# One program instead of two: tokens normalised ahead of and beside batch 0's projections, expert choice in pieces inside batch 0, rows gathered by token number

## The chip, the cores and the metric

The kernel runs on one core of a Trainium2 chip. The metric is the device time of one execution in microseconds, the median of three runs; the profile is of one further execution. PE is TensorE, ACT ScalarE, DVE VectorE, POOL GpSimd, SP the engine whose queue issues most transfers.

## What is computed

The input x is 16 batches x 512 tokens x 128 channels. The output is x + attention(xn) + expert(xn), with xn the layer norm of x:

```
xn = _layernorm(x)
# attention, 16 heads of 8 channels, causal
scores = sips_alpha[0] * tanh((q @ k.T) / sips_beta[0])
       + lam * hamming                       # from tanh(xn @ hex_w.T), 6 codes
       + lat                                 # from tanh(xn @ q6_w.T), mixed per head
out = softmax(where(causal, scores, -inf)) @ v @ out_w.T
# one expert of 8 for each token, 128 -> 512 -> 128
expert_idx = argmax(xn @ Wr.T + br)
y = relu(xn @ W1[e].T + b1[e]) @ W2[e].T + b2[e]     # e = expert_idx of the token
```

## The kernel before

There are two programs, one behind the other with a meeting of all engines between them.

**`setup`** loads x into `z` (64 tiles of 128 tokens), transposes the weights on PE, works out the small parameters on DVE (up to `flag`, which says whether the scores need a shift; here they do not, and the branches `general` are not taken), and normalises all tokens in loops over pairs of batches: DVE takes the statistics (`token_stats`, L361), `half_stats` turns them into mean and 1/root for 32 tiles at a time, DVE writes `xn` (L392), PE transposes it (L341), ACT copies it to `xT` (L276), SP stores it to DRAM as `xn_transposed` (`xt_d`, L224), PE multiplies it with the router's weights (L347) and DVE adds the bias and stores the logits (L399).

**`layer`** begins by reading back the first two batches (`load_x`), computes for batch 0 codes, mixed, q, k, v on PE in this order (`PROLOGUE`), splits q, k and mixed into bf16 parts on DVE (four operations of 512 columns each: L920, L922, L929, L931), sends the parts to DRAM and reads them back as stacks `QS`, `RK`, `LK` by way of SP. Behind these splits DVE runs `route()` (L1059 to L1099) in one piece: the argmax as a one-hot table of 64 tiles x 8 experts, two matmuls for the ranks inside a tile and the totals of tiles, a scan over the tiles, the position of each token among 72 slots of 128 rows (`posu`), and the expert of each slot (`etile`).

Then come 16 batches x 20 steps. A step is one chunk of 1024 score columns: PE fills `raw` (L642), ACT takes tanh in place (L864), PE adds the linear part (L653), ACT writes exp to `S` (L873). PE works two chunks ahead (`add_lin_and_fill`). Five steps make four heads: POOL masks `S` (L1164, L1167, L1175), PE weighs V with it into the PSUM bank `pv` (L703), DVE copies that out (`take_values`, L995), PE transposes it (L728), DVE divides (`take_outputs`, L1002). Beside this a table gives each step its jobs. A job is a piece of PE work into bank `misc` ("m") or `pv` ("p"), which DVE must take before PE may write the next job of that bank: `ATTN_JOBS` (the next batch's projections), `MERGE_JOBS`, `W_JOBS` in batches 0 and 1 (eight jobs `w0` to `w7` each, that transpose the experts' weights, stored to DRAM), and `F_JOBS` in batches 2 to 13 (`fxA`, `fxB`: transposes of 3 x 128 sorted rows; `h`, `y`: the experts' two layers). Every engine runs its own list in order.

In batches 0 and 1 DVE also normalises all 64 tiles a second time, 32 a batch, with the token's number in column 128 (`normalise`, L1016, L1018), and POOL scatters each tile to its place in `x_sorted` with one indirect DMA (`scatter`, L1180). At the start of batch 2 POOL waits for all of them (`xs_done`); only then SP may read the first sorted rows (`load_rows`, L1308) into `xin`. The results go back to the tokens' places with indirect DMAs (`send`, L1189).

## Time and profile before

| | us |
|---|---|
| median of 3 runs (905.19 to 910.76) | 909.26 |
| the profiled execution | 907.45 |
| its span, first to last instruction | 905.5 |
| first tanh of batch 0 | 128.44 |
| PE, ACT, DVE, POOL busy in the span | 723.0, 659.4, 487.6, 301.8 |

The span falls into a head without score work (0 to 128.44), batches 0 and 1, batches 2 to 13 with expert work, and the last two. The rows further down cut the span at the first tanh of a batch.

### The profile page before, as it was taken

Reading aid. Unit: us, or ns where it says so; the run is one execution under the profiler, and the core shown is the slowest. Engines: PE = TensorE matmul, PEld = TensorE weight load, DVE = VectorE, ACT = ScalarE, POOL = GpSimd, SP = SyncE. Lnnn points to the kernel's source line nnn. Section 1 sums busy time; section 2 is a strip of 40 time slices with the busy share of each in tenths; the row PEclk is TensorE's granted clock in tenths of the full one; section 3 lists DMA queues with packets and bytes.
Section 4 is the critical chain, followed back from the end, with each engine's and each line's share of the span. In section 5 each row is a group of like instructions: output and inputs, shape, how many; then the busy total and the mean of one; then the engine's idle time right before and its main releaser. Section 6 shows DMA issues by size and latency. Waiting matters only on the chain.

```text
span 905.5 us, 18488 instructions
## 1 busy us (share of the span) xinstructions
PE 723.0 (80%) x6294; PEld 409.8 (45%) x6294; DVE 487.6 (54%) x1305; ACT 659.4 (73%) x679; POOL 301.8 (33%) x351
## 2 busy tenths in 40 slices
PE   0379436677589898989898989899998989897666
PEld 0268113223155554646464646454555545553222
DVE  2763587567364645455555555555555554545152
ACT  0112028767579887888888887889898979899993
POOL 8000007777624242323232323333232413232221
PEclk9999999999899999999999999999999999999897
DMA  8642548757567777667676757585867577634582
GB/s 212 225 159 93 149 109 228 228 175 208 160 140 208 174 196 185 181 182 202 171 200 172 204 161 196 159 198 170 194 184 191 173 174 205 164 112 109 100 243 82
DMA packets 107584, 157.98 MB, mean 174 GB/s; under 512 B 13406, under 2 KB 74744, under 8 KB 104952
## 3 DMA queue, kind: packets, MB, share of 16 engines
q1 hardware_dynamic: 99464, 140.87, 59.1%
q0 software_dynamic: 4352, 8.95, 2.9%
q10 hardware_dynamic: 3664, 6.87, 2.2%
q8 instruction: 53, 0.87, 0.4%
q14 instruction: 51, 0.42, 0.1%
HBM read 106.85 MB, written 48.75 MB: 172 GB/s over the span
## 4 chain that ended last, share of the span: by engine, by line
PE 49%; DVE 14%; ACT 7%; issue 3%; POOL 0%; DMA 0%; ACTq 0%; POOLq 0%
PE pv L703 15%; PE raw L653 8%; ACT S L873 5%; PE misc L790 5%; PE pv L783 4%; PE pv L728 4%; DVE oT L995 3%; DVE rest L922 3%; DVE hid L983 3%; PE misc L733 2%; PE raw L642 2%; ACT raw L864 2%; PE pv L790 2%; PE misc L768 2%; PE pv L748 1%
## 5 line engine op out<-in xcount | busy, mean ns | idle before, releaser
L873 ACT ACTIVATE S<-raw,par 128x1024 f32<-128x1024 f32 x320 | 355.5, 1111 | 118.0 <-PE raw L653 117.5
L864 ACT ACTIVATE raw<-raw 128x1024 f32<-128x1024 f32 x320 | 325.9, 1019 | 33.6 <-PE raw L642 33.6
L653 PE MATMUL raw<-QS,LK 63*128 63x512 bf16 (+3 forms) x1024 | 199.4, 306 | 37.2 <-ACT S L873 36.1
L642 PE MATMUL raw<-QS,RK 64*128 64x512 bf16 (+3 forms) x1024 | 200.0, 307 | 13.6 <-DMA RK<-k_parts 13.6
L703 PE MATMUL pv<-S,V 128*9 128x512 f32 (+3 forms) x2048 | 174.8, 461 | 27.9 <-DVE hid L983 10.6
L1164 POOL TENSOR_SCALAR_AFFINE_SELECT S<-S 128x512 f32<-128x512 f32 x64 | 40.5, 633 | 332.2 <-ACT S L873 332.0
L653 PEld LDWEIGHTS raw<-QS,LK 63*128 63x128 f16 x1024 | 72.6, 95 | 162.3 <-ACT S L873 98.1
L995 DVE COPY oT<-pv 128x512 f32<-128x512 f32 x64 | 44.3, 692 | 137.5 <-PE pv L703 137.5
L1189 POOL DMA_INDIRECT y_by_token<-ysb,idt x72 | 69.6, 966 | 86.8 <-DVE ysb L990 75.0
L703 PEld LDWEIGHTS pv<-S,V 128*9 128x9 f32 x2048 | 44.7, 91 | 89.4 <-issue 68.6
L642 PEld LDWEIGHTS raw<-QS,RK 64*128 64x128 bf16 x1024 | 73.4, 96 | 17.4 <-DMA RK<-k_parts 14.5
L1167 POOL TENSOR_SCALAR_AFFINE_SELECT S<-S 128x1024 f32<-128x1024 f32 x64 | 70.6, 1103 | 0.0
L983 DVE TENSOR_SCALAR hid<-pv,w 128x128 f32<-128x128 f32 x192 | 54.1, 344 | 28.7 <-PE pv L783 28.2
L783 PE MATMUL pv<-xsT,w 128*128 128x128 f32 x384 | 55.3, 287 | 14.7 <-DVE hid L983 12.6
L790 PE MATMUL misc<-w,hid 128*128 128x128 f32 x480 | 65.8, 280 | 0.0
L790 PEld LDWEIGHTS misc<-w,hid 128*128 128x128 f32 x480 | 58.2, 191 | 3.3 <-DVE ysb L990 2.5
L783 PEld LDWEIGHTS pv<-xsT,w 128*128 128x128 f32 x384 | 46.5, 191 | 26.2 <-DVE hid L983 18.5
L1175 POOL TENSOR_SCALAR_AFFINE_SELECT S<-S 128x512 f32<-128x512 f32 x64 | 41.6, 650 | 31.5 <-ACT S L873 31.4
L728 PE MATMUL pv<-ident,oT 128*128 128x128 f32 x256 | 42.0, 287 | 12.5 <-DVE oT L995 12.1
L728 PEld LDWEIGHTS pv<-ident,oT 128*128 128x128 f32 x256 | 26.8, 140 | 37.2 <-DVE oT L995 36.0
L276 ACT COPY xT<-raw 128x512 f32<-128x512 f32 x16 | 9.3, 586 | 38.3 <-PE raw L341 28.5
L1002 DVE RECIPROCAL rec<-pv 128x16 f32<-128x16 f32 x64 | 16.5, 258 | 35.6 <-PE pv L728 35.3
(200 smaller groups left out, 884.5 us busy)
## 6 DMA issues: line engine op xcount, KB each, us to landing
w<-w_transposed_b SPq DMA_DIRECT2D x72, 320.0 KB, 4.8
w<-w_transposed_b SPq DMA_DIRECT2D x72, 258.0 KB, 3.8
QS<-q_parts SPq DMA_DIRECT2D x48, 256.0 KB
RK<-k_parts SPq DMA_DIRECT2D x48, 256.0 KB
QS<-a_parts SPq DMA_DIRECT2D x16, 480.0 KB, 5.0
QS<-ah_parts SPq DMA_DIRECT2D x16, 480.0 KB, 7.5
q_parts<-partsQ SPq DMA_DIRECT2D x16, 384.0 KB, 2.6
k_parts<-partsK SPq DMA_DIRECT2D x16, 384.0 KB, 3.2
```

What stands on the lines that cost most here:

```text
L642: m = mm(raw[n % NBUF][:, col:col + T - qs], RK[b % 2][:, h, kt * P:(kt + 1) * P], QS[b % 2][0:RK_ROWS, h, qs:T], start=col // T not in ba ...
L653: yield mm(raw[n % NBUF][:, col:col + T - qs], LK[b % 2][LIN0:ROWS, kt * P:(kt + 1) * P], QS[b % 2][LIN0:ROWS, h, qs:T], start=False, stop ...
L703: m = mm(pv[j * HP:j * HP + HD + 1, qs:T], V1[b % 2][:, kt, q * QH + j, :], S[:, Q % 2, cc, col:col + T - qs], start=(kt == 0), stop=(kt = ...
L728: m = nc.tensor.transpose(pv[:, t * P:(t + 1) * P], oT[:, t * P:(t + 1) * P], ident[:])
L783: m = mm(ps[:, c * P:(c + 1) * P], w1[i][:, c * P:(c + 1) * P], xsT[:, i, 0:P], start=True, stop=True)
L790: m = mm(ps[:, 0:P], hid[i][:, c, :], w2[i][:, c * P:(c + 1) * P], start=(c == 0), stop=(c == FC - 1))
L864: nc.scalar.activation(x, x, ACT.Tanh).then_inc(t_done, 1)
L873: nc.scalar.activation(S[:, Q % 2, c, :], raw[n % NBUF][:], ACT.Exp, scale=par[:, 0:1]).then_inc(e_done, 1)
L983: m = v.tensor_scalar(hid[i][:, c, :], ps[:, c * P:(c + 1) * P], w1[i][:, F + c:F + c + 1], 0.0, ALU.add, ALU.max)
L995: v.tensor_copy(oT[:], pv[:]).then_inc(oT_ok, 1)
L1167: gp.affine_select(out=x, in_=x, compare_op=ALU.is_ge, fill=0.0, base=0, pattern=[[0, QH], [0, 2], [1, P]], channel_multiplier=-1).then_in ...
L1189: gp.indirect_dma_start(out=y_d, out_offset=bass.IndirectOffsetOnAxis(ap=idt[:, k % 2, i:i + 1], axis=0), in_=ysb[:, i, 0:D], in_offset=No ...
```

## The change

- `setup` and `layer` become one program with no meeting between. Loops are written out. x is loaded in five transfers (`X_LOADS`), all at the head of SP's queue; the small weights move to ACT's queue. The rows of zeros and the zero rows of `QS` are written by DMA from a table that DVE clears.
- `xn` is written by POOL (`normalise(b)`, four `tensor_scalar` of 128x128 a batch) in three groups of 2, 6 and 8 batches (`X_GROUPS`), each as soon as its statistics are there. ACT copies the transposes and issues two stores a batch: `xn_transposed` and the new `xn_by_token`. The transposes of batches 0 and 1 stay in SBUF (`xTr`). PE computes the logits of four batches at once in four column groups.
- Batch 0's projections come in the order q, k, codes, mixed, v, with `turn_x` of batches 2 and 3 between them.
- Of the expert choice only `route_pick` (L865 to L870) stays ahead of batch 0. The rank and total matmuls are jobs of step 1, the scan, tiles, positions and slots are spread over steps 1 to 10 of batch 0.
- Normalising a second time and the scatters are gone. Instead DVE writes one-hot tables (`hot_rows`, eight calls at the steps in `HOT_STEPS`), PE multiplies them in four jobs `s0` to `s3` of 16 matmuls, and `token_ids` gives the token number of every slot's row. POOL then gathers the rows of a group from `xn_by_token` with three indirect DMAs (`gather`), at step 16 for the next batch's `fxA` and at step 3 for `fxB`. The transfers from `x_sorted` leave SP's queue.

```diff
+X_LOADS = ((0, 2), (2, 5), (5, 8), (8, 12), (12, 16))
+X_GROUPS = ((0, 2), (2, 8), (8, 16))
+NXT, NXN = 6, 5
+HOT = 8
...
+R_JOBS = {0: [(1, "p", "rank"), (1, "m", "tot"), (13, "m", "s0"), (17, "m", "s1")], 1: [(2, "m", "s2"), (9, "m", "s3")]}
+HOT_STEPS = {(0, 11): (0, 0), (0, 12): (0, 1), (0, 14): (1, 0), (0, 15): (1, 1), (0, 18): (2, 0), (0, 19): (2, 1),
+             (1, 5): (3, 0), (1, 7): (3, 1)}
+IDS_STEP = (1, 10)
...
+GATHER_A, GATHER_B = 16, 3
...
-            for name in PROLOGUE:
-                job(-1, name)
-            pe.wait_ge(oh_ok, 1)
-            oh = scratch["ohb"].rearrange("p t e -> p (t e)")
-            mm(pv[:, 0:T], scratch["tri"], oh, start=True, stop=True).then_inc(rank_full, 1)
-            mm(raw[1][:, 0:T], scratch["onesb"], oh, start=True, stop=True).then_inc(rank_full, 1)
...
+            def turn_x(b):
+
+                pe.wait_ge(xn_ok, b + 1)
+                if b >= 2 * NBUF:
+                    pe.wait_ge(xnT_ok, b - 2 * NBUF + 1)
+                for t in range(TT):
+                    m = nc.tensor.transpose(turn[b % (2 * NBUF)][:, t * P:(t + 1) * P], xn[b % NXN][:, t, :], ident[:])
+                m.then_inc(xnT_full, 1)
+
+            def logits(r):
+
+                pe.wait_ge(xnT_ok, 4 * r + 4)
+                if r > 0:
+                    pe.wait_ge(gq_ok, r)
+                for j in range(4):
+                    m = mm(pv[j * HP:(j + 1) * HP, :], wrT[:], x_turned(4 * r + j), start=True, stop=True)
+                m.then_inc(gq_full, 1)
+                pe.wait_ge(gq_ok, r + 1)
+                if r > 0:
+                    pe.wait_ge(lg_out, r)
+                turn_tiles(misc, lambda t: lgT[:, t * P:(t + 1) * P]).then_inc(gt_full, 1)
+
...
+            turn_x(0)
+            turn_x(1)
+            pe.wait_ge(weights_ok, 1)
+            pe.wait_ge(flag_ok, 1)
+            job(-1, "q")
+            turn_x(2)
+            job(-1, "k")
+            turn_x(3)
+            job(-1, "codes")
+            pe.wait_ge(mix_in, 16)
+            job(-1, "mixed")
+            job(-1, "v")
+            for b in range(4, 8):
+                turn_x(b)
+            pe.wait_ge(b1_ok, 1)
+            pe.wait_ge(used["m"], len(PROLOGUE))
+            logits(0)
+            logits(1)
+            for r in (2, 3):
+                for b in range(4 * r, 4 * r + 4):
+                    turn_x(b)
+                logits(r)
+            pe.wait_ge(lg_out, 4)
             with general(pe):
                 maxima(0, len(PROLOGUE))
+            pe.wait_ge(rows_clear, 16 * 6)
+            pe.wait_ge(ones_in, 32)
             fill_raw(0)
-            pe.wait_ge(rank_read, 1)
             fill_raw(1)
 
...
+            def turned(b):
+
+                act.wait_ge(xnT_full, b + 1)
+                if b >= 2 + NXT:
+                    act.wait_ge(xt_sent[(b - 2) % NXT], (b - 2) // NXT * 16)
+                    act.wait_ge(gq_full, (b - NXT) // 4 + 1)
+                nc.scalar.copy(x_turned(b), turn[b % (2 * NBUF)]).then_inc(xnT_ok, 1)
+                if b >= 2:
+                    act.wait_ge(xnT_ok, b + 1)
+                    act.dma_start(xt_d[b], xT[(b - 2) % NXT]).then_inc(xt_sent[(b - 2) % NXT], 16)
+                act.wait_ge(xn_ok, b + 1)
+                act.dma_start(xn_d[b * T:(b + 1) * T, :].rearrange("(t p) d -> p t d", p=P), xn[b % NXN]).then_inc(xn_sent[b % NXN], 16)
+
+            def logits_turned(r):
+                act.wait_ge(gq_full, r + 1)
+                if r > 0:
+                    act.wait_ge(gt_full, r)
+                nc.scalar.copy(lgT, pv[:]).then_inc(gq_ok, 1)
...
+            def hot_rows(r, half):
+
+                link, tiles = route_link, slice((2 * r + half) * HOT, (2 * r + half + 1) * HOT)
+                if r > 0:
+                    bank, n = TURN[(r - 1) // 2, f"s{r - 1}"]
+                    dve.wait_ge(full[bank], n + 1)
+                ids, numbers = hot_id[half][:, :, 0:NSLOT], hot_id[half][:, :, NSLOT:2 * NSLOT]
+
+                def along(x, n):
+                    return x[:, tiles].rearrange("p (t a) -> p t a", a=1).to_broadcast([P, HOT, n])
+
+                v.tensor_tensor(hot_lo[half], along(lo, P), lanes[:].rearrange("p (a n) -> p a n", a=1).to_broadcast([P, HOT, P]),
+                                ALU.is_equal)
+                link(v.tensor_tensor(ids, along(slot_n, NSLOT),
+                                     slots[:].rearrange("p (a n) -> p a n", a=1).to_broadcast([P, HOT, NSLOT]), ALU.is_equal))
+                link(v.tensor_tensor(numbers, ids, along(tiles_n, NSLOT), ALU.mult))
+                v.tensor_scalar(ids, ids, p1[:], None, ALU.mult).then_inc(hot_ok, 1)
...
-                if b < 2:
-                    for tile in share(NTOK // 2, i):
-                        normalise(b * (NTOK // 2) + tile)
+                if b == 0 and i in (1, 2, 4):
+                    route_scan({1: 1, 2: 2, 4: 4}[i], {1: 0, 2: 1, 4: 0}[i])
+                if b == 0 and i == 5:
+                    route_scan(8, 1)
+                    route_scan(16, 0)
+                if b == 0 and i == 6:
+                    route_scan(32, 1)
+                    route_tiles()
+                if b == 0 and i == 8:
+                    route_positions()
+                if b == 0 and i == 10:
+                    route_slots()
+                if (b, i) in HOT_STEPS:
+                    hot_rows(*HOT_STEPS[b, i])
+                if (b, i) == IDS_STEP:
+                    dve.wait_ge(tables_ok, 1)
+                    token_ids()
...
+            def normalise(b):
+
+                if b >= NXN:
+                    pool.wait_ge(xnT_full, b - NXN + 1)
+                    pool.wait_ge(xn_sent[b % NXN], b // NXN * 16)
+                for t in range(TT):
+                    tile = b * TT + t
+                    m = gp.tensor_scalar(xn[b % NXN][:, t, :], z[:, tile, :], mean[:, tile:tile + 1], rstd[:, tile:tile + 1],
+                                         ALU.subtract, ALU.mult)
+                m.then_inc(xn_ok, 1)
+
+            for k, (b0, b1_) in enumerate(X_GROUPS):
+                pool.wait_ge(rstd_ok, k + 1)
+                for b in range(b0, b1_):
+                    normalise(b)
...
-            def scatter(tile):
-                pool.wait_ge(xs_ok, tile + 1)
-                gp.indirect_dma_start(out=xs_d, out_offset=bass.IndirectOffsetOnAxis(ap=posu[:, tile:tile + 1], axis=0),
-                                      in_=xs[tile % NXS], in_offset=None).then_inc(xs_sent[tile % NXS], 16)
+            def gather(b, name):
+
+                k = group(b, name)
+                if k == 0:
+                    pool.wait_ge(ids_ok, 1)
+                else:
+                    before = (b, "fxA") if name == "fxB" else (b - 1, "fxB")
+                    bank, n = TURN[before]
+                    pool.wait_ge(used[bank], n + 1)
+                for i in range(FG):
+                    gp.indirect_dma_start(out=xin[:, i, :], out_offset=None, in_=xn_d,
+                                          in_offset=bass.IndirectOffsetOnAxis(ap=gidx[:, k * FG + i:k * FG + i + 1], axis=0)
+                                          ).then_inc(fx_in, 16)
...
+                if i == GATHER_A and b + 1 < B and kind_of(b + 1) == "ffn":
+                    gather(b + 1, "fxA")
+                if i == GATHER_B and kind_of(b) == "ffn":
+                    gather(b, "fxB")```

Three places show how work moves.

DVE before, behind batch 0's projections (`V_0` is v's copy; all rows with `S` are `route()`, whose tables lie in `S`):

```order
L956 COPY V_0<-misc 128x64x8
L1059 TENSOR_REDUCE S<-S 128x64
L1060 TENSOR_TENSOR S<-S 128x512
L1061 TENSOR_TENSOR S<-S 128x512
L1062 TENSOR_REDUCE S<-S 128x64
L1063 TENSOR_TENSOR S<-S 128x512
L1064 CAST S<-S 128x512
L1066 COPY S<-raw 128x512
```

DVE in the changed kernel, batch 0, steps 11 to 13 (`hid<-misc` 128x512 are the copies of jobs w5 and w6; the rows at L929 to L934 are `hot_rows`; L792 takes `s0`):

```order
L784 COPY hid<-misc 128x512
L929 TENSOR_TENSOR hid<-lo,lanes 128x1024
L931 TENSOR_TENSOR w_2<-slot_n,slots 128x8x72
L933 TENSOR_TENSOR w_2<-w_2,tiles_n 128x8x72
L934 TENSOR_SCALAR w_2<-w_2,p 128x8x72
L812 COPY oT<-pv 128x512
L929 TENSOR_TENSOR w_2<-lo,lanes 128x1024
L931 TENSOR_TENSOR rows<-slot_n,slots 128x8x72
L933 TENSOR_TENSOR rows<-rows,tiles_n 128x8x72
L934 TENSOR_SCALAR rows<-rows,p 128x8x72
L819 RECIPROCAL rec<-pv 128x16
L821 TENSOR_TENSOR at<-pv,rec 128x4x32
```

Where small normalising operations stood between the takes of a step, whole tables of 1024 and 576 columns stand now, ahead of `oT` and of w6's copy.

PE in the changed kernel, the same steps (step 13 begins with L400; L405 is w6, L460 the job `s0`):

```order
L400 MATMUL pv<-ident,oT 128x128 x4
L405 MATMUL misc<-ident,w_1 128x128 x4
L460 MATMUL misc<-w_2,hid 128x144 x8
L460 MATMUL misc<-rows,w_2 128x144 x8
L325 MATMUL raw<-QS,LK 128x256
L314 MATMUL raw<-QS,RK 128x512
```

Between w6 and the score work of step 14 there now stands a second job on the bank `misc`.

PE before, from the end of the first program to the first score matmul (L752 codes, L756 mixed, L748 q, L750 k, L759 v, L820 and L821 rank and totals):

```order
L752 MATMUL misc<-xTr,hexT 128x512
L756 MATMUL misc<-ht,mixS 128x512
L748 MATMUL misc<-xTr,wqkvT 128x512
L750 MATMUL misc<-xTr,wqkvT 128x512
L759 MATMUL misc<-wqkvT,xTr 128x128 x4
L820 MATMUL pv<-S 128x512
L821 MATMUL raw<-S 128x512
```

PE in the changed kernel, the first part of the head (L507 are the transposes of `turn_x`, four a batch; L422 q, L424 k, L426 codes, L430 mixed, L433 v; L516 and L405 are `logits(0)`):

```order
L507 MATMUL raw<-ident,S 128x128 x8
L422 MATMUL misc<-xTr,wqkvT 128x512
L507 MATMUL raw<-ident,S 128x128 x4
L424 MATMUL misc<-xTr,wqkvT 128x512
L507 MATMUL raw<-ident,hid 128x128 x4
L426 MATMUL misc<-xTr,hexT 128x512
L430 MATMUL misc<-ht,mixS 128x512
L433 MATMUL misc<-wqkvT,xTr 128x128 x4
L507 MATMUL raw<-ident,hid 128x128 x4
L507 MATMUL raw<-ident,S 128x128 x12
L516 MATMUL pv<-xTr,wrT 32x512 x2
L516 MATMUL pv<-S,wrT 32x512 x2
```

The projections stand among the transposes of the first eight batches; those of the last eight and the other three calls of `logits` follow, and the first score matmul is behind all of them.

## Rows read from the trace of the kernel before

**Rows 1.** Windows by batch; engine: us busy (x instructions); then clock, DMA share, GB/s.

```profile
128.40:179.40 51.00, 34.64 (x281) 14.61 (x278) 32.67 (x91) 39.08 (x41) 32.67 (x36) 0.97 0.73 201
179.40:233.60 54.20, 39.07 (x332) 17.17 (x332) 37.12 (x102) 40.32 (x42) 40.23 (x45) 0.91 0.65 180
233.60:288.40 54.80, 43.55 (x390) 24.34 (x391) 26.99 (x72) 40.44 (x43) 18.66 (x22) 0.94 0.67 179
288.40:334.90 46.50, 42.95 (x404) 25.24 (x403) 25.33 (x66) 40.35 (x42) 15.09 (x18) 1.00 0.71 186
805.20:847.60 42.40, 33.67 (x315) 14.75 (x313) 16.41 (x32) 39.81 (x43) 11.22 (x14) 0.96 0.50 117
```

**Rows 2.** Timeline of PE, the head: start, us, line, tiles, count, [idle before].

```profile
22.16 0.87 PE L321 MATMUL misc<-ident,wqkv 128*128 128x128 f32 x3 [22.16 <-DMA b<-in_L_ffn_b_dram]
...
39.10 2.14 PE L341 MATMUL raw<-ident,xn 128*128 128x128 f32 x8 [6.63 <-DVE xn L392]
...
102.24 2.07 PE L750 MATMUL misc<-xTr,wqkvT 128*128 128x512 f32 x2 [1.61 <-DVE rest L922]
...
127.37 1.89 PE L642 MATMUL raw<-QS,RK 64*128 64x512 bf16 x6 [13.56 <-DMA RK<-k_parts]
```

**Rows 3.** Timeline of ACT and its DMA queue, the head.

```profile
1.32 0.44 ACTq L243 DMA_DIRECT2D plog<-in_L_attn_sips_beta_dram  x1
...
40.45 0.58 ACT L276 COPY xT<-raw 128x512 f32<-128x512 f32 x1 [3.83 <-PE raw L341]
...
94.28 0.59 ACT L880 ACTIVATE ht<-misc 64x512 f32<-64x512 f32 x1 [3.46 <-PE misc L752]
128.44 1.93 ACT L864 ACTIVATE raw<-raw 128x1024 f32<-128x1024 f32 x2 [33.57 <-PE raw L642]
```

**Rows 4.** Timeline of DVE, the head.

```profile
9.32 1.94 DVE L361 BATCH_NORM_STATS2 stats<-z  x8 [9.32 <-DMA z<-in_L_attn_x_dram]
...
25.31 0.29 DVE L410 COPY wqkvT<-misc 128x128 f32<-128x128 f32 x1
...
33.06 0.14 DVE L463 TENSOR_SCALAR flag<-plog 1x1 int32<-1x1 f32 x1
33.24 0.21 DVE L370 TENSOR_TENSOR norm_mean_sq<-stats 128x32 f32<-128x32 f32 x1
...
37.94 2.14 DVE L392 TENSOR_SCALAR xn<-z,mean,rstd 128x128 f32<-128x128 f32 x8
...
97.09 0.69 DVE L920 CAST partsA<-misc 128x512 bf16<-128x512 f32 x1 [7.37 <-PE misc L756]
...
99.00 0.69 DVE L931 TENSOR_TENSOR partsA<-rest,partsA 128x512 bf16<-128x512 f32 x1
...
108.69 0.67 DVE L1059 TENSOR_REDUCE S<-S 128x64 f32<-128x512 f32 x1
...
115.77 0.17 DVE L1073 COPY S<-S 128x8 f32<-128x8 f32 x1
...
124.68 0.69 DVE L1089 TENSOR_TENSOR S<-S 128x512 f32<-128x512 f32 x1
```

**Rows 5.** Timeline of POOL, the head.

```profile
5.22 0.28 POOL L300 TENSOR_SCALAR_AFFINE_SELECT ident<-ident 128x128 f32<-128x128 f32 x1 [0.23 <-POOL ident L299]
```

**Rows 6.** DMA issues from 0 to 95 us: count, KB each, median us to landing.

```profile
z<-in_L_attn_x_dram SPq DMA_DIRECT2D x4, 0.5 KB, 11.7
...
mix<-mix_over_alpha ACTq DMA_DIRECT2D x1, 2.2 KB, 1.4
```

**Rows 7.** Groups by shape, batch 0, DVE: busy, mean ns, idle before.

```profile
L929 DVE CAST partsQ<-rest 128x512 bf16<-128x512 f32 x1 | 2.0, 1979 | 0.0
...
L1096 DVE TENSOR_TENSOR S<-S 128x576 f32<-128x576 f32 x1 | 0.8, 757 | 0.0
...
L929 DVE CAST partsK<-rest 128x512 bf16<-128x512 f32 x1 | 0.4, 427 | 0.0
```

**Rows 8.** The same for POOL.

```profile
L1180 POOL DMA_INDIRECT x_sorted<-xin,posu x9 | 8.8, 980 | 49.2 <-DVE xin L1018 47.5 <-issue 1.4 <-DVE xsT L1018 0.3
...
L1167 POOL TENSOR_SCALAR_AFFINE_SELECT S<-S 128x1024 f32<-128x1024 f32 x3 | 3.3, 1106 | 0.0
```

**Rows 9.** Waits in batch 2: who for whom, us, times, longest.

```profile
PE misc L733 <- DMA xin<-x_sorted: 5.5, 1, 5.5
```

**Rows 10.** Groups by shape, batch 3, POOL.

```profile
L1164 POOL TENSOR_SCALAR_AFFINE_SELECT S<-S 128x512 f32<-128x512 f32 x4 | 2.5, 631 | 21.9 <-ACT S L873 21.9
```

**Rows 11.** The page's groups over the whole span: busy, mean ns.

```profile
L703 PE MATMUL pv<-S,V 128*9 128x512 f32 (+3 forms) x2048 | 174.8, 461 | 27.9 <-DVE hid L983 10.6
```

882 lines of the change are left out of this document (406 added, 476 removed).

## The prediction

> **What bounds it now.** I read the windows cut at the first tanh of each batch, then the timelines of the head, then the waits. Batch 3, an ordinary batch with expert work, takes 46.5 us with PE busy 43.0 of them: PE bounds it. Batch 14, without jobs of the experts, takes 42.4 with ACT at 39.8: ACT is the floor, 20 steps of 2.12 [rows 1]. Batches 0 to 2 take 51.0, 54.2 and 54.8. In the first two PE is busy only 34.6 and 39.1, ACT 39 and 40; DVE stands at 32.7 and 37.1, POOL at 32.7 and 40.2, in short pieces between which masks and takes arrive late [rows 1]. The head is 128.44 us without score work [rows 3]. PE does its first matmul at 22.16, held by a transfer, its first transpose of xn at 39.10, and before its first score matmul it waits 13.56 for `RK` [rows 2]. So three things are to be priced: the head, batches 0 and 1, batch 2.
>
> **The head.** The old order is a chain: weights (22.2), parameters (to 33.2), 16 batches through DVE, PE, ACT and SP (37.9 to about 89), projections and splits (to 108), `route()` (108.7 to 128.2) beside which the stacks come in. In the new one everything on PE is still in order: the first fill stands behind 16 `turn_x` and four `logits`. I walk along it.
> - Weights: twelve issues on ACT's queue, 0.44 each [rows 3], are out at about 6.5. They no longer stand behind two 1 MB quarters of z in SP's queue. A lone small store lands after 1.4, a quarter of z after 11.7 [rows 6]: bounds 8 and 18. I take 11, nearer the lone one since the queues differ.
> - Parameters: from `wqkvT` at 25.31 to `flag` at 33.20 are 7.9 [rows 4], all still there, with five inverse-root operations of 0.23 (1.2) in between: 12 to 21. The statistics of batches 0 and 1 lie in the wait ahead.
> - DVE then does 24 statistics of 0.24 (1.94 for 8), 8 variance operations of about 0.22, the q split and an inverse root: 5.8 + 1.8 + 2.6 + 1.2 = 11.4, to 32.4. A split is 97.09 to 99.69, 2.6 [rows 4]. PE's transposes of batches 0 and 1 and q lie beside it.
> - Only now is batch 2 normalised: POOL 4 x 0.3 (a 128x128 select takes 0.28 [rows 5]), four transposes 1.05 (half of 2.14), k 2.07, transposes 1.05, codes 2.07, tanh 0.6, mixed 2.07, two operations of its split 1.4, v 2.07 [rows 2, 3, 4]: 13.6, to 46.
> - ACT paces batches 4 to 7: copy 0.58, a wait on it 0.2, two issues at 0.44 to 0.5 make 1.8 a batch [rows 3]; 47 + 7.2 = 54.2. Two `logits`: copy 0.6, transposes 1.05, matmuls 1.1, copy 0.6: 57.6. The four matmuls of 512 columns go to four column groups, as the 2048 of L703 do, whose 461 ns each add up to 5.4 times the 174.8 us in which they ran [rows 11]; if they ran one after the other (2.07 each), each call would be some 7 longer, on the path three times. Root with its table 1.5, inverse root 1.2, POOL 1.2, transposes 1.05: 62.5.
> - Batches 8 to 15 at 1.8, one copy of logits: 77.5. Last `logits` and bias 3.5, fill 1.0: 82. Some 20 handovers of 0.2 that I have not listed: **86**.
> So the head loses 42.4 us. q, k and mixed are split by 46 and the stacks read back long before 86, so the 13.56 does not come back; `route_pick` (4 us) hides behind the first two fills and tanh.
>
> Unknown is the price of POOL's `tensor_scalar`: nothing like it runs there. Below stands the select's 0.28; the farthest row is 1.1 for 1024 columns [rows 8]. At 1.1 a batch costs 4.4 and paces the last eight, 8 x 2.6 = 21 more. I take 0.3, the same number of columns. The Trainium skill speaks against the move: GPSIMD Engine Reference, section "3.1 Elementwise — side-by-side cycle accounting", has VectorE about twice as fast. As a mechanism here: twice DVE's 2.14/8 [rows 4] is 0.54, a batch 2.2 instead of ACT's 1.8, 3 us over eight batches and 1 in the two lead-ins: 864. I give that 0.1 of the chance, inside the forecast's 0.62.
>
> **Batches 0 and 1.** Removed: 32 normalisings and copies a batch on DVE and 32 scatters on POOL, 0.98 each with 0.3 between [rows 8]: 41 of POOL's 51 and 54 us with the masks. Added on DVE in batch 0, from the same code's rows: scan and tiles 115.77 to 124.68 = 8.9, positions 5 x 0.72 = 3.6 [rows 4], slots 4 x 0.2 + 2 x 0.76 + 0.2 = 2.5, rank, tot and a copy 1.8. A `hot_rows` call: 576 columns cost 0.757 [rows 7] and 512 cost 0.69 [rows 4], so 1024 cost 1.2; 1.2 + 0.76 + 0.76 + about 0.45 with gaps = 3.3 (a lower bound of 2.6 if the 16-bit output is quicker, an upper of 3.6).
> What makes this bite is a meeting point. In step 13 two jobs use `misc`: PE cannot write `s0` before DVE has copied w6, and DVE comes to w6 only after everything listed for steps 0 to 12. Up to there: splits of k, mixed, q 7.8, codes 1.1, v 0.6, w0 to w6 4.2, values and outputs 2.4, rank and tot 1.8, scan and tiles 8.9, positions 3.6, slots 2.5, two `hot_rows` 6.6: 39.5. DVE starts when PE's k is there, 3.9 after the first tanh (2.0 for tanh, PE's step, 2.07), and loses about 1 in step 1, which has the same double job. So `s0` goes at 44.5 at the earliest, where steps of 2.12 would be at 30. Behind it 1.3 for 16 matmuls and 5.5 steps of 2.12: batch 0 takes about **57.5**. In batch 1 `s2` (step 2) and `s3` (step 9) are such points too: DVE comes with 1 us of arrears and has to do, up to w4 in step 9, splits of k and mixed and the first half of q 6.6, codes and v 1.7, w0 to w4 3.0, values and outputs 2.4, merge and proj 1.3, `s2` 0.3, two `hot_rows` 6.6: 22. 3.9 + 1 + 22, then 1.3 and 9.5 steps: 48.3. Together 106 against 105.2: **+0.8**. The gain from the scatters is spent on the tables. Bounds: 96, if DVE's arrears were nearly absorbed by PE's lead of two steps; 114 with the calls at 3.6 and a DVE idle in front of every double job.
>
> **Batch 2.** The 5.5 wait for the first sorted rows [rows 9] goes: the gather for `fxA` is issued in step 16 of batch 1, after `token_ids` in step 10, with five steps to land. The last eight scatters go as well. I take batch 3's 46.5 plus 1 for a stretch at the lower clock (0.94 here, 1.00 there [rows 1]): 47.5 for 54.8, **-7.3**.
>
> **Batches 2 to 15.** POOL gets six gathers a batch, some 7.7 us on an engine that waits 21.9 us for exp [rows 10]. They stand behind the mask of step 15 (or 0) and end before that of step 19 (or 4). Their rows are wanted five and eight steps later. DVE loses two tiny operations; one of its casts may run beside a gather. Beside the old scatters such a cast took 1.98, where its peer took 0.43 [rows 7]. The Trainium skill (SBUF — State Buffer, "Who interferes with whom") says that a cast of this kind and GpSimd shut each other out; the trace agrees by those two numbers. I charge **+1** for all batches. PE bounds them, so DVE's 0.6 brings nothing.
>
> **Sum.** 905.5 - 42.4 + 0.8 - 7.3 + 1 = 857.6 of span, with the 1.95 around it 859.6. The profiled execution of before, 907.45, is 1.8 under its median. I predict 860.
>
> **Rivals.**
> - Head slow: POOL at 0.6 to 1.1 a tile, weights at 18, or the logits matmuls one after the other. +10 to +25: 870 to 885. For it: no row shows that operation; against: the select's 0.28.
> - DVE's arrears absorbed: batches 0 and 1 together 96: 850. For it: batch 14's DVE idles 26 of 42 us [rows 1]; against: the double jobs.
> - It does not do what its title says: nothing of the normalising runs beside a score step, for the fill is last in PE's order. I hold this for certain, and it is in the sum. Taken further, if the second half of the head also waited for stores (1 to 2 us a batch on the ring of five), the start would be at 100: 874; in the first rival's chance.
> - Slower than before: the gathers. If each triple (3 x 1.28 = 3.8) stood in front of a mask with PE waiting, 7.7 a batch over 12 batches is 92: 952. It decides from 4.7 us a batch on (57/12). Against it is POOL's 21.9 of waiting.
>
> **Chances.** Forecast (845 to 869) 0.62; absorbed 0.12; head slow 0.21; gathers 0.02; something near no change 0.03. About 1% is what a measurement of this kernel can tell from none. Faster by more 0.95, within 0.03, slower 0.02. The range 843 to 884 leaves out the ends of both rivals.
>
> **What would show it.** First tanh near 86, with PE's first matmul near 11 and `flag` near 21; POOL's normalising near 0.3 a tile; ACT's copies from batch 8 on 1.8 apart. In batch 0 a stall of PE before `s0`, DVE busy above 45 of 57. Batch 2 without a wait for `xin`. Batches 3 to 13 within 0.5 of 46.6. The forecast is wrong if the first tanh is beyond 95, or batches 0 and 1 differ from 106 by more than 8.

## The result and the profile after

The changed kernel takes 899.1 us (median of 9 runs, 897.39 to 901.17), the kernel before 905.5 (9 runs, 903.85 to 910.76). The ratio is 0.9919 with a 95% interval of 0.9895 to 0.9943: a gain of 0.8%. The prediction was 860, with a range of 843 to 884. Its profiled execution has a span of 898.2 us, against the 905.5 of before and the 857.6 of the forecast's sum.

Where those 40.6 us lie is read from the first tanh of each batch on ScalarE (the same cuts as in [rows 1]):

| stretch | before | forecast | after | after - forecast |
|---|---|---|---|---|
| head, to the first tanh | 128.44 | 86 | 98.97 | +13.0 |
| batches 0 and 1 | 105.20 | 106 | 124.11 | +18.1 |
| batch 2 | 54.74 | 47.5 | 46.62 | -0.9 |
| batches 3 to 13 | 516.85 | +1 (all batches from 2 on) | 525.84 | +8.0 |
| batch 14 | 42.33 | 42.3 | 44.96 | +2.6 |
| batch 15 and the end | 57.92 | 57.9 | 57.65 | -0.3 |

The windows of the changed kernel, cut at the same places (the head, batches 0, 1, 2, 3, 4, 14; columns as in [rows 1], the first number pair is the stretch and its length):

```profile
0.00:99.00 99.00, 40.12 (x144) 20.85 (x145) 42.67 (x166) 19.80 (x32) 54.74 (x85) 0.82 0.75 196
99.00:162.20 63.20, 44.33 (x314) 19.96 (x312) 49.52 (x91) 39.46 (x40) 9.54 (x9) 0.75 0.47 135
162.20:223.10 60.90, 44.02 (x364) 20.01 (x364) 36.24 (x59) 40.57 (x43) 15.42 (x15) 0.86 0.48 129
223.10:269.70 46.60, 41.14 (x390) 23.69 (x391) 24.82 (x60) 40.29 (x42) 19.14 (x22) 1.00 0.72 197
269.70:318.00 48.30, 44.17 (x405) 25.50 (x404) 25.32 (x62) 40.42 (x43) 21.11 (x24) 0.96 0.69 179
318.00:365.00 47.00, 42.86 (x405) 25.17 (x404) 25.33 (x62) 40.44 (x43) 21.10 (x24) 1.00 0.69 185
795.50:840.50 45.00, 36.09 (x315) 15.15 (x313) 16.38 (x32) 40.01 (x42) 11.25 (x14) 0.89 0.46 110
```

Three things stand out. POOL is busy 54.7 of the 99 us of the head. In batches 0 and 1, DVE has 49.5 and 36.2 us of work where it had 32.7 and 37.1 [rows 1], and PE's clock is 0.75 and 0.86 where it was 0.97 and 0.91. From batch 3 on, a batch takes 47.0 instead of 46.5, and every second one 48.3 at a clock of 0.96.

**The head.** The page's group of POOL's normalising in the changed kernel (busy, mean ns, idle before):

```profile
L1161 POOL TENSOR_SCALAR S<-z,mean,rstd 128x128 f32<-128x128 f32 x40 | 32.0, 812 | 20.2 <-DVE rstd L987 20.2
```

A tile costs 812 ns, where the same operation is 0.27 on DVE [rows 4] and I had assumed 0.3 on POOL. In the last eight batches POOL writes its 32 tiles without a gap from 65.79 to 90.60, 0.78 from start to start, so 3.1 us a batch. The timeline of ACT at the end of the head shows the pace (start, us, then the operation, with the idle time before it in brackets):

```profile
88.71 0.59 ACT L647 COPY S<-raw 128x512 f32<-128x512 f32 x1 [1.87 <-PE raw L507]
89.33 0.34 ACTq L650 DMA_DIRECT2D xn_transposed<-S  x1
89.70 0.45 ACTq L652 DMA_DIRECT2D xn_by_token<-hid  x1
91.81 0.58 ACT L647 COPY S<-raw 128x512 f32<-128x512 f32 x1 [2.51 <-PE raw L507]
...
98.97 1.01 ACT L607 ACTIVATE raw<-raw 128x1024 f32<-128x1024 f32 x1 [2.27 <-PE raw L314]
```

The copies of the last two batches are 3.1 apart; ACT's copy and two issues fill only about half of that.

**Batches 0 and 1.** Timeline of DVE in batch 0 (its first tanh is at 98.97), around the first product of the one-hot tables:

```profile
138.54 0.68 DVE L784 COPY hid<-misc 128x512 f32<-128x512 f32 x1
139.15 1.21 DVE L929 TENSOR_TENSOR hid<-lo,lanes 128x1024 bf16<-128x1024 f32 x1
140.28 0.75 DVE L931 TENSOR_TENSOR w<-slot_n,slots 128x576 bf16<-128x576 f32 x1
141.06 0.76 DVE L933 TENSOR_TENSOR w<-w,tiles_n 128x576 bf16<-128x576 bf16 x1
141.85 0.62 DVE L934 TENSOR_SCALAR w<-w,p 128x576 bf16<-128x576 bf16 x1
...
146.78 0.68 DVE L784 COPY hid<-misc 128x512 f32<-128x512 f32 x1
149.66 0.31 DVE L792 COPY idacc<-misc 128x144 f32<-128x144 f32 x1 [2.20 <-PE misc L460]
```

The first four rows behind the copy are one call of `hot_rows`, 3.3 us as forecast. The copy of w6, which frees the bank for `s0`, ends at 147.46, 48.5 us behind the first tanh, where I had 44.5. Who waits for whom, in batches 0 and 1 of the changed kernel, first PE and then DVE (us in total, times, longest):

```profile
PE raw L325 <- ACT S L619: 11.1, 12, 1.3
PE misc L460 <- DVE hid L784: 5.8, 3, 3.3
PE pv L375 <- DVE rest L737: 4.3, 2, 2.3
...
DVE oT L812 <- PE pv L375: 11.8, 5, 5.2
DVE hid L784 <- PE misc L405: 8.1, 6, 2.2
```

PE's waits for what DVE has to do add up to 21.3 us in these two batches, and to 6.1 in the kernel without tables further down. DVE waits for PE in turn, but that is idle time of an engine that has some to spare: without tables its two kinds of waits shown here are even 21.7.

**Batches 3 to 13.** Two rows of ACT in batch 5 (its tanh of steps 7 and 8):

```profile
380.91 1.02 ACT L607 ACTIVATE raw<-raw 128x1024 f32<-128x1024 f32 x1
...
384.07 1.02 ACT L607 ACTIVATE raw<-raw 128x1024 f32<-128x1024 f32 x1
```

From tanh to tanh they are 3.16 apart, in each ordinary batch; in the kernel before that step takes 2.75. The other nineteen steps agree to 0.02, but for step 8 of every second batch. DVE, then POOL, just ahead of it:

```profile
378.15 1.23 DVE L744 CAST partsA<-rest 128x512 bf16<-128x512 f32 x1
...
375.71 1.09 POOL L1200 DMA_INDIRECT rows<-xn_by_token,gidx  x1 [0.30 <-issue]
376.81 0.65 POOL L1176 TENSOR_SCALAR_AFFINE_SELECT S<-S 128x512 f32<-128x512 f32 x1
377.40 1.11 POOL L1179 TENSOR_SCALAR_AFFINE_SELECT S<-S 128x1024 f32<-128x1024 f32 x1
378.45 0.64 POOL L1187 TENSOR_SCALAR_AFFINE_SELECT S<-S 128x512 f32<-128x512 f32 x1
```

The cast of the second part of the mixed split takes 1.23. The gathers end at 376.80, the three masks stand behind them, and two of them fall on the cast. In the kernel before, one mask falls on it (batch 5, DVE, then POOL):

```profile
396.25 0.82 DVE L929 CAST partsA<-rest 128x512 bf16<-128x512 f32 x1
...
396.15 0.64 POOL L1175 TENSOR_SCALAR_AFFINE_SELECT S<-S 128x512 f32<-128x512 f32 x1 [0.33 <-ACT S L873]
```

A stretch at the lower clock, 3.4 us long, comes in addition. Two of its six windows in batches 3 to 13:

```profile
288.10:291.50 3.40, 2.87 (x13) 0.88 (x14) 0.27 (x2) 1.71 (x2) 0.00 (x0) 0.50 0.90 234
383.60:387.00 3.40, 3.10 (x15) 1.04 (x17) 0.17 (x2) 1.48 (x2) 0.00 (x0) 0.51 0.82 213
```

The granted clock is 0.50, the 1.2 GHz of its two levels. The stretch begins 18.4 us into the batch, behind the long wait of step 7, and costs 1.5 us in step 8. Before the change it is at the same place in batches 4, 8 and 12, now in 3, 5, 7, 9, 11 and 13.

### The profile page after: what moved, and what is told of

Read it like the earlier page. It is cut to its first block, busy times and chain, and to the rows that moved or that the text cites. A ratio compares the mean times of both kernels' runs of the same rounds, so it can differ in the third digit from the quotient of the medians.

```text
span 898.2 us, 17781 instructions
## 1 busy us (share of the span) xinstructions
PE 723.3 (81%) x6278; PEld 393.6 (44%) x6278; DVE 470.6 (52%) x1111; ACT 665.4 (74%) x686; POOL 352.8 (39%) x421
## 4 chain that ended last, share of the span: by engine, by line
PE 56%; DVE 20%; ACT 10%; issue 7%; POOL 5%; DMA 1%; ACTq 0%; POOLq 0%; DVEq 0%
PE pv L375 17%; PE raw L325 10%; ACT S L619 7%; PE misc L475 5%; PE pv L468 4%; PE pv L400 4%; PE misc L405 3%; DVE rest L737 3%; POOL S L1161 3%; DVE oT L812 3%; PE raw L314 3%; DVE hid L800 3%; ACT raw L607 3%; POOL hid L1161 2%; PE pv L424 2%
## 5 line engine op out<-in xcount | busy, mean ns | idle before, releaser
L619 ACT ACTIVATE S<-raw,par 128x1024 f32<-128x1024 f32 x320 | 355.6, 1111 | 138.6 <-PE raw L325 138.3
L607 ACT ACTIVATE raw<-raw 128x1024 f32<-128x1024 f32 x320 | 325.9, 1019 | 2.3 <-PE raw L314 2.3
L325 PE MATMUL raw<-QS,LK 63*128 63x512 bf16 (+3 forms) x1024 | 203.9, 311 | 35.5 <-ACT S L619 35.2
L314 PE MATMUL raw<-QS,RK 64*128 64x512 bf16 (+3 forms) x1024 | 204.4, 313 | 1.7 <-issue 1.7
L375 PE MATMUL pv<-S,V 128*9 128x512 f32 (+3 forms) x2048 | 179.0, 469 | 19.2 <-DVE hid L800 10.6
L1176 POOL TENSOR_SCALAR_AFFINE_SELECT S<-S 128x512 f32<-128x512 f32 x64 | 42.8, 668 | 355.7 <-ACT S L619 355.5
L325 PEld LDWEIGHTS raw<-QS,LK 63*128 63x128 f16 x1024 | 73.4, 96 | 164.3 <-ACT S L619 104.6
L812 DVE COPY oT<-pv 128x512 f32<-128x512 f32 x64 | 44.2, 691 | 139.3 <-PE pv L375 139.2
L1209 POOL DMA_INDIRECT y_by_token<-rows,idt x72 | 71.3, 990 | 55.5 <-DVE rows L807 40.8
L1200 POOL DMA_INDIRECT rows<-xn_by_token,gidx x72 | 71.2, 989 | 51.1 <-DVE rows L786 32.9
L375 PEld LDWEIGHTS pv<-S,V 128*9 128x9 f32 x2048 | 44.5, 91 | 81.4 <-issue 78.6
L314 PEld LDWEIGHTS raw<-QS,RK 64*128 64x128 bf16 x1024 | 74.5, 97 | 4.6 <-issue 2.8
L1179 POOL TENSOR_SCALAR_AFFINE_SELECT S<-S 128x1024 f32<-128x1024 f32 x64 | 73.0, 1141 | 0.0
L468 PE MATMUL pv<-rows,w 128*128 128x128 f32 x384 | 55.2, 287 | 19.7 <-DVE hid L800 17.6
L468 PEld LDWEIGHTS pv<-rows,w 128*128 128x128 f32 x384 | 46.5, 191 | 31.2 <-DVE hid L800 23.5
L1187 POOL TENSOR_SCALAR_AFFINE_SELECT S<-S 128x512 f32<-128x512 f32 x64 | 43.4, 678 | 35.8 <-ACT S L619 35.8
L400 PE MATMUL pv<-ident,oT 128*128 128x128 f32 x256 | 42.0, 286 | 16.0 <-DVE oT L812 16.0
L400 PEld LDWEIGHTS pv<-ident,oT 128*128 128x128 f32 x256 | 26.8, 140 | 40.6 <-DVE oT L812 39.4
L1161 POOL TENSOR_SCALAR S<-z,mean,rstd 128x128 f32<-128x128 f32 x40 | 32.0, 812 | 20.2 <-DVE rstd L987 20.2
```

Of the source, the lines that this page charges most:

```text
L314: m = mm(raw[n % NBUF][:, col:col + T - qs], RK[b % 2][:, h, kt * P:(kt + 1) * P], QS[b % 2][0:RK_ROWS, h, qs:T], start=col // T not in ba ...
L325: yield mm(raw[n % NBUF][:, col:col + T - qs], LK[b % 2][LIN0:ROWS, kt * P:(kt + 1) * P], QS[b % 2][LIN0:ROWS, h, qs:T], start=False, stop ...
L375: m = mm(pv[j * HP:j * HP + HD + 1, qs:T], V1[b % 2][:, kt, q * QH + j, :], S[:, Q % 2, cc, col:col + T - qs], start=(kt == 0), stop=(kt = ...
L400: m = nc.tensor.transpose(pv[:, t * P:(t + 1) * P], oT[:, t * P:(t + 1) * P], ident[:])
L468: m = mm(ps[:, c * P:(c + 1) * P], w1[i][:, c * P:(c + 1) * P], xsT[:, i, 0:P], start=True, stop=True)
L607: nc.scalar.activation(x, x, ACT.Tanh).then_inc(t_done, 1)
```

## The experiments

Each begins from the changed kernel. Stage times are read from the first tanh of each batch, in the profiled execution. In the rounds of the experiments the kernel before took 906.4 to 907.4 (medians) where it took 905.5 with the changed kernel's 899.1, so a median set against 899.1 is good to some 2 us. A and B are the theory and the rival of the expectation. `no_tables`, `no_hot` and `no_products` take the numbers of the tokens as constants, so other rows are gathered and the output is not the reference's.

**norm_dve.** The last eight batches are normalised on DVE; the biases of the logits stand between them.

```diff
-            for r in range(4):
-                add_bias(r)
+            add_bias(0)
+            add_bias(1)
+            dve.wait_ge(rstd_ok, 3)
+            dve.wait_ge(xn_ok, 8)
+            for b in range(8, 13):
+                normalise(b)
+            add_bias(2)
+            for b in range(13, 16):
+                normalise(b)
+            add_bias(3)
...
-            for k, (b0, b1_) in enumerate(X_GROUPS):
+            for k, (b0, b1_) in enumerate(X_GROUPS[0:2]):
```

> The changed kernel with the last eight batches normalised on VectorE (0.27 us a tile in the kernel before) in place of GpSimd (0.81 us a tile in the changed kernel); nothing else moves. Theory A (GpSimd's price per tile paces the last eight batches, 3.1 us each): they fall to the 1.8 of ScalarE's copy and two issues, 8 x 1.3 = 10.4 less, and one or two lead-in tiles less; first tanh at 98.97 - 10.4 - 2 = 86 to 89. Rival B (TensorE's transposes at half clock, 1.11 a batch, with their handovers, or the stores behind the ring of five, pace it just as much): first tanh at 95 to 99. By A the kernel takes 887 to 890, by B 895 to 899.

890.72 us, ratio to before 0.982 (0.9784 to 0.9856). First tanh at 91.62, 7.35 earlier. ACT's copies on this kernel's timeline:

```profile
74.36 0.58 ACT L647 COPY S<-raw 128x512 f32<-128x512 f32 x1 [1.57 <-issue]
...
79.64 0.58 ACT L647 COPY S<-raw 128x512 f32<-128x512 f32 x1 [2.06 <-PE raw L507]
...
81.31 0.58 ACT L647 COPY S<-raw 128x512 f32<-128x512 f32 x1 [1.08 <-PE raw L507]
...
82.88 0.58 ACT L647 COPY S<-raw 128x512 f32<-128x512 f32 x1 [0.99 <-PE raw L507]
```

The last two are 1.57 apart, where A said 1.8, though PE's four transposes still take 1.07 at a granted clock of 0.50. POOL's price was the pace. Only 7.35 of the expected 10 to 13 come, because of the gap between the fourth and the fifth of the last eight copies (the first two rows), in which the chain of `logits` runs (last copy of a group, matmuls, copy of the logits, transposes). It is 5.3 us long here (74.36 to 79.64) and in the changed kernel (79.41 to 84.70). There POOL went on normalising through it, so that the copy behind 84.70 followed 1.56 later: part of its price had been hidden.

**no_tables.** No table work in batches 0 and 1.

```diff
-R_JOBS = {0: [(1, "p", "rank"), (1, "m", "tot"), (13, "m", "s0"), (17, "m", "s1")], 1: [(2, "m", "s2"), (9, "m", "s3")]}
+R_JOBS = {}
...
-                if (b, i) in HOT_STEPS:
-                    hot_rows(*HOT_STEPS[b, i])
...
```

> The changed kernel with the tables of expert choice left out of batches 0 and 1 (scan, tiles, positions, slots, eight calls of hot_rows, the products rank, tot, s0 to s3); the numbers of tokens and of experts are constants instead, so which rows are gathered is not the reference's. Gathers, scatters and the rest stay. Theory A (VectorE's added work and the double jobs behind it make batches 0 and 1 124.1 long): together they fall to 95 to 98, near twice an ordinary batch. Rival B (TensorE's half clock, granted during 60 us of these two batches, or the expert weights' transfers hold them): they stay at 110 or more, since nothing of that is taken away. Kernel by A 871 to 874, by B 885 or more.

870.56 us, ratio 0.9603 (0.9565 to 0.9642). Batches 0 and 1 take 92.66 together, a little under A's range. The two batches as one window, in the changed kernel and then without tables:

```profile
99.00:223.10 124.10, 88.35 (x678) 39.97 (x676) 85.76 (x149) 80.03 (x82) 24.97 (x24) 0.80 0.47 132
```

```profile
98.40:191.10 92.70, 72.70 (x613) 33.15 (x610) 41.93 (x75) 78.91 (x82) 19.36 (x24) 0.88 0.61 172
```

The table work is 43.8 us of DVE (85.8 less 41.9) and costs 31.4 us of time. The transfers of the expert weights stayed, so they don't make the 124 us. By the two windows, half of the 31.4 is busy time of PE (88.4 for 72.7) and half its idle time (35.8 for 20.0). Of the 15.7 of busy time the products, rank and tot are 6.4. The other 9.3 lies in the same matmuls as before and goes with the lower granted clock, 0.80 for 0.88. The clock rises without anything done about it, so the half clock comes with the table work; how much of the 31.4 it makes by itself was not tested.

**spread.** The same work in other steps.

```diff
-R_JOBS = {0: [(1, "p", "rank"), (1, "m", "tot"), (13, "m", "s0"), (17, "m", "s1")], 1: [(2, "m", "s2"), (9, "m", "s3")]}
-HOT_STEPS = {(0, 11): (0, 0), (0, 12): (0, 1), (0, 14): (1, 0), (0, 15): (1, 1), (0, 18): (2, 0), (0, 19): (2, 1),
-             (1, 5): (3, 0), (1, 7): (3, 1)}
-IDS_STEP = (1, 10)
+R_JOBS = {0: [(1, "p", "rank"), (1, "m", "tot"), (14, "m", "s0"), (18, "m", "s1")], 1: [(10, "m", "s2"), (14, "m", "s3")]}
+HOT_STEPS = {(0, 11): (0, 0), (0, 12): (0, 1), (0, 15): (1, 0), (0, 17): (1, 1), (1, 5): (2, 0), (1, 7): (2, 1),
+             (1, 10): (3, 0), (1, 12): (3, 1)}
+IDS_STEP = (1, 14)
```

> The changed kernel with the same table work in other steps: s0 from step 13 to 14 and s1 from 17 to 18 of batch 0, s2 from step 2 to 10 and s3 from 9 to 14 of batch 1, four calls of hot_rows in each batch in place of six and two, token_ids in step 14 of batch 1. Total work on VectorE is the same (49.5 + 36.2 us busy). Theory A (the length is set by where VectorE's backlog meets a job that must wait for its bank): VectorE then has 43 us in each batch, batches 0 and 1 take 104 to 112 together. Rival B (the sum of VectorE's work alone, or the clock, sets it): 120 to 125, one batch gains what the other loses. Kernel by A 879 to 887, by B 896 to 900.

899.16 us, ratio 0.9907 (0.9879 to 0.9935). Batches 0 and 1: 60.2 + 61.1 = 121.4, with DVE at 46.6 and 39.3. B, though the reason it gives isn't shown: taking these double jobs away was worth 2.7, and batch 2 gave 1.5 of it back (48.1 for 46.6). PE's waits in batches 0 and 1 of this kernel:

```profile
PE misc L460 <- DVE hid L784: 6.1, 3, 3.5
...
PE misc L460 <- DVE rows L934: 3.5, 1, 3.5
```

A product still waits for a take, and now also for the last row of a `hot_rows`. That call had come late because DVE, ahead of it, had waited 2.2 us for `s0` and 1.8 for w7.

**gather_b4.** One number.

```diff
-GATHER_A, GATHER_B = 16, 3
+GATHER_A, GATHER_B = 16, 4
```

> The changed kernel with one number changed: the second gather of a batch is issued in step 4, behind the mask of that step, in place of step 3, ahead of it. In the changed kernel step 7 to 8 takes 3.16 us in every ordinary batch where it took 2.75, and the only longer instruction is VectorE's cast of the mixed split, 1.23 in place of 0.82, beside a mask that the gather has pushed onto it. Theory A (the mask pushed by the gather stretches that cast): the step goes back to 2.75 in batches 2 to 13, 12 x 0.41 = 4.9 less; if the stretches of half clock come every second batch because of that longer wait, they go back to every fourth and give some 4 more. Rival B (the gathers' own work or traffic costs it wherever they stand): batches stay at 46.98. Kernel by A 890 to 894, by B 899.

882.25 us, ratio 0.971 (0.9669 to 0.9751): 16.9 under the changed kernel by the medians (15.0 by the spans of the profiled executions), more than A said. DVE and POOL of this kernel in the same step of batch 5:

```profile
376.55 0.43 DVE L744 CAST partsA<-rest 128x512 bf16<-128x512 f32 x1
...
375.04 1.10 POOL L1179 TENSOR_SCALAR_AFFINE_SELECT S<-S 128x1024 f32<-128x1024 f32 x1
376.29 0.98 POOL L1200 DMA_INDIRECT rows<-xn_by_token,gidx  x1 [0.15 <-issue]
377.58 0.96 POOL L1200 DMA_INDIRECT rows<-xn_by_token,gidx  x1 [0.30 <-issue]
...
379.79 0.65 POOL L1187 TENSOR_SCALAR_AFFINE_SELECT S<-S 128x512 f32<-128x512 f32 x1
```

The cast stands beside a gather and takes 0.43; of the masks that used to fall on it one is done before, the other comes behind the gathers. PE's wait for DVE in that step falls from 1.46 to 0.65. Step 7 takes 2.35, which is also less than the 2.75 of the kernel before, since there too a mask lay on the cast. From batch 2 to batch 13 no stretch of half clock is left:

```profile
225.20:779.10 553.90, 512.56 (x4812) 300.74 (x4813) 293.62 (x731) 485.03 (x493) 247.78 (x283) 1.00 0.70 186
```

Batches 3 to 13 take 508.1 for 525.8: 17.7 less. That is 11 x 0.81 = 8.9 from the step, and 6 x 1.5 = 9 from the clock. The head, batches 0 and 1, and batch 14 are 0.8, 1.3 and 1.4 longer, batch 2 is 0.8 shorter; none of this was tried.

**pad.** The same kernel, one more operation on DVE ahead of that cast.

```diff
...
+                    if name == "mixed" and F_FROM <= b < F_TO:
+                        link(v.tensor_tensor(pad[:], pad[:], pad[:], ALU.add))
```

> The kernel with the second gather in step 4 (batches 46.18, no stretch of half clock in batches 2 to 13) with one more operation on VectorE in batches 2 to 13: an addition over 576 columns, some 0.8 us, just ahead of the cast of the mixed split. Gather and masks stay where they are. Theory A (the stretches of half clock in the changed kernel come from the longer wait of TensorE in step 7, whatever makes it): the step goes from 2.35 to 3.1 and the stretches come back, about every second batch, 1.5 us each. Rival B (they come with where the gather stands): the step goes to 3.1, and no stretch comes.

891.5 us, ratio 0.9828 (0.978 to 0.9876). Step 7 takes 3.01, and three stretches of 3.4 us come back, in batches 6, 11 and 13, each 1.4 to 1.7 long in step 8. Gathers and masks had not moved, so it is the wait of TensorE that brings them: with a step 7 of 2.35 there is none in batches 3 to 13, with 2.75 three, with 3.01 three, with 3.16 six. The other kernels bear it out: all five with a step 7 of 2.35 (`gather_b4`, `fine`, `both`, `coarse`, `warm`) have no such stretch, all six with 3.16 have five or six. B falls, but A's "every second batch" is not met either.

**no_hot.** `hot_rows` builds nothing (its first two calls clear the tables); the products s0 to s3 stay.

```diff
+                if r > 0:
+                    dve.sem_inc(hot_ok, 1)
+                    return
+                v.memset(hot_lo[half], 0.0)
+                v.memset(hot_id[half], 0.0).then_inc(hot_ok, 1)
+                return
...
```

> The changed kernel in which hot_rows builds nothing (the one-hot tables are zeroed once) and the numbers of tokens are constants, while the products s0 to s3 on TensorE, their waits for VectorE and their places stay, and so do scan, tiles, positions and slots. Without any table work batches 0 and 1 took 92.7 together, with all of it 124.1: 31.4 to divide. Theory A (VectorE's hot_rows, 8 x 3.2 = 25.6 us of its 43.8 added, are most of it, each call a block in front of a take that TensorE waits for): 103 to 108. Rival B (the 64 matmuls of the products and their waits on the misc bank are the cost): 114 or more.

885.56 us, ratio 0.9762 (0.9714 to 0.981). Batches 0 and 1 take 109.5: 14.6 less, DVE at 61.2.

**no_products.** The counterpart.

```diff
-R_JOBS = {0: [(1, "p", "rank"), (1, "m", "tot"), (13, "m", "s0"), (17, "m", "s1")], 1: [(2, "m", "s2"), (9, "m", "s3")]}
+R_JOBS = {0: [(1, "p", "rank"), (1, "m", "tot")]}
...
-                if r > 0:
-                    bank, n = TURN[(r - 1) // 2, f"s{r - 1}"]
-                    dve.wait_ge(full[bank], n + 1)
...
```

> The changed kernel with hot_rows and the rest of VectorE's table work kept and the products s0 to s3 and their takes left out; the numbers of tokens are constants. hot_rows then waits for no product. Theory A (VectorE's work): batches 0 and 1 still take 114 to 120. Rival B (products and misc bank): 105 or less. If both this and the kernel without hot_rows gain more than half of the 31.4, it is the coupling of the two, each waiting for the other.

888.41 us, ratio 0.9794 (0.9745 to 0.9842). Batches 0 and 1 take 113.1: 11.0 less, with DVE's work as large as ever at 85.2. A missed by 1.5 in `no_hot` and by 0.9 here, B by 4.5 and by 8. So A is the nearer, but not alone: 14.6 come back for 24.6 us of DVE's work, and 11.0 for four products that take PE 5.6 us (2.1, then 1.2 each). So about half of the 11.0 is more than PE's own work on them, in waits or at the lower clock. The mark that was set for a coupling of the two, more than half of the 31.4 back in both runs, was not met in either: 14.6 and 11.0 together make 25.6, and 5.8 is left for the rest of the table work. The wait that this edit removes from `hot_rows` was not the cost, for in the changed kernel no `hot_rows` has to wait at it.

**fine.** Three things: normalising on DVE, the gather in step 4, and a new schedule of the table work: half calls, two sets of tables, products in other steps, one scan a step, and w2 in step 5 in place of 4.

```diff
-HOT_STEPS = {(0, 11): (0, 0), (0, 12): (0, 1), (0, 14): (1, 0), ...
+HOT_STEPS = {(0, 11): (0, 0, 0), (0, 12): (0, 0, 1), (0, 14): (0, 1, 0), (0, 15): (0, 1, 1), (0, 17): (1, 0, 0), ...
...
-                if r > 0:
-                    bank, n = TURN[(r - 1) // 2, f"s{r - 1}"]
+                if r > 1 and part == 0:
+                    bank, n = TURN[S_BATCH[r - 2], f"s{r - 2}"]
...
```

> The changed kernel with three things: the last eight batches normalised on VectorE, the second gather in step 4, and the table work in smaller pieces: sixteen half calls of hot_rows of 1.2 and 1.9 us, two sets of one-hot tables, so that no call waits for the product before it, products s0 to s3 in steps without another job on the misc bank (16 of batch 0; 10, 12, 16 of batch 1), scans one a step. VectorE's total stays. Theory A (blocks of 3 to 9 us and double jobs make the loss): batches 0 and 1 together 104 to 112, first tanh 91 to 92, batches 2 to 13 at 46.2, kernel 855 to 865. Rival B (VectorE's 86 us of work in these two batches, whatever the pieces): 118 to 122, kernel 868 to 874.

855.74 us, ratio 0.9431 (0.9395 to 0.9467): A, and the fastest of all, 5.7% under the kernel before. First tanh at 92.53 (0.5 beyond A), batches 0 and 1 at 109.3 with 85 us of DVE's work as before, batches 3 to 13 at 508.1. Its windows (head, batch 0, batch 1, batches 2 to 13):

```profile
0.00:92.50 92.50, 40.10 (x144) 20.55 (x145) 50.68 (x198) 19.79 (x31) 30.29 (x53) 0.79 0.79 210
92.50:148.30 55.80, 41.80 (x298) 18.05 (x296) 42.98 (x81) 39.55 (x41) 8.52 (x9) 0.76 0.54 153
148.30:201.80 53.50, 43.39 (x380) 21.93 (x380) 41.81 (x69) 40.60 (x42) 13.63 (x14) 0.87 0.50 136
201.80:757.10 555.30, 514.22 (x4812) 301.08 (x4813) 293.74 (x731) 485.26 (x494) 248.67 (x285) 1.00 0.70 187
```

**both.** The first two of the three, tables untouched.

> The changed kernel with VectorE normalising the last eight batches and the second gather in step 4, its table work untouched. If the parts add up: first tanh 91 to 92, batches 0 and 1 at 121 to 125, batches 2 to 13 at 46.2, kernel 899 - 7.5 - 16 = 873 to 877. What lies between this and 855.7 is then what the schedule of the table work gives. If they don't (the half clock moves elsewhere): above 880.

873.51 us, ratio 0.9623 (0.9578 to 0.9669). First tanh 92.12, batches 0 and 1 at 122.2, batches 3 to 13 at 508.0. The two parts add up (899.1 less 8.4 and 16.9 is 873.8), and what is left to 855.7, 17.8 by medians of which the one of `both` has two runs 4.7 apart, is the schedule of the tables. In the profiled executions (871.16 and 857.68) it is 13.5, of which 12.9 lie in batches 0 and 1.

**coarse.** As `fine`, but each call of `hot_rows` in one piece.

```diff
...
+HOT_STEPS = {(0, 12): (0, 0), (0, 15): (0, 1), (0, 18): (1, 0), (1, 1): (1, 1), (1, 5): (2, 0), (1, 8): (2, 1), (1, 12): (3, 0),
+             (1, 14): (3, 1)}
...
```

> The kernel with the three changes at once (VectorE normalises the last eight batches, second gather in step 4, table work in half calls) in which a call of hot_rows is one block of 3.2 us again, in steps 12, 15, 18 of batch 0 and 1, 5, 8, 12, 14 of batch 1; the two sets of tables and the steps of the products stay. With half calls batches 0 and 1 take 109.3 together, in the changed kernel 124.1. Theory A (the length of the blocks makes the loss): 117 or more. Rival B (the double jobs and the waits of hot_rows for the product before it, both gone here too, made it): 108 to 112.

863.33 us, ratio 0.9523 (0.9486 to 0.9561). Batches 0 and 1 take 113.1, one over B's range and four under A's. Of the 12.9 us by which the schedule shortens them, 9.1 come from the rest (two sets of tables, scans one a step, products and calls in other steps, three calls in batch 0 and five in batch 1), 3.8 from the halves. `spread` had single jobs and an even share too, and gained 2.7. Which part of the rest gives the 9.1 was not told apart. The second set doesn't spare `hot_rows` a wait, for it had none in `spread` either; it lets a call stand ahead of the product before it.

**warm.** As `fine`, each transpose of xn twice in the last eight batches.

```diff
-                for t in range(TT):
+                for t in list(range(TT)) * (2 if b >= 8 else 1):
```

> The same kernel with half calls, in which TensorE does each transpose of xn twice in the last eight batches (the second overwrites the first with the same numbers), so that it is busier there; it runs at half clock for 26.7 us before the first tanh and 31.8 in batch 0. Theory A (the half clock in batch 0 is only a mark of TensorE waiting for VectorE and costs little): the head is 0 to 2 longer, 92.5 to 94.5, batch 0 within 1 of 55.7. Rival B (it is carried in from the head, and costs): half clock in the head falls below 15 us, batch 0 falls by 3 or more.

859.77 us, ratio 0.9463 (0.9432 to 0.9495). The 26.7 and 31.8 us at half clock of the expectation don't hold: as twice (1 - clock) times the length of a window, `fine` has 38 us in the head from 40.0 on and 27 in batch 0, `warm` 23 and 25. The head's second part and batch 0 of this kernel:

```profile
40.00:93.80 53.80, 30.19 (x147) 19.29 (x146) 26.87 (x95) 14.64 (x23) 13.48 (x16) 0.79 0.76 228
...
93.80:151.00 57.20, 40.91 (x298) 18.64 (x296) 43.42 (x81) 39.32 (x40) 7.55 (x9) 0.78 0.53 149
```

The busier engine was granted more in the head (0.79; `fine` has 0.64 from 40.0 to 92.5), and nothing came of it: the head is 1.3 longer, batch 0 takes 57.2 for 55.7, which is also 0.5 more than A allowed. B falls: the half clock of batch 0 stayed when that of the head shrank, so it is not carried in from there. What it costs within batch 0 stays open, since it hardly changed there.

## Why the prediction missed

- **What bounds it:** read rightly. Batch 2 lost its wait for the sorted rows and takes 46.62 (forecast 47.5), a batch with expert work goes by PE, and the head's old chain is gone: its 128.44 fell by 29.5.
- **Head 86, measured 98.97.** PE's first matmul stands at 12.76 (11), `flag` at 23.1 (21), the second group's inverse root ends at 33.3 (32.4): 1 to 2 us each. The failed term is "I take 0.3, the same number of columns". The select of [rows 5] was no measure for an operation with two per-partition operands; a tile took 0.812. The last eight batches went at 3.1 each instead of 1.8, and `norm_dve` shows 7.35 of the 13 to be POOL's pace there. Nearly all the rest lies ahead: the last group's inverse root was ready at 65.7 where the forecast had 60.3. POOL's price has a part in this too, its four tiles of batch 2 took 3.1 for 1.2; how the other 3.5 came about was not tried. From that point on the forecast holds once DVE normalises: in `norm_dve` the first tanh is 26.5 behind it, in the forecast 25.7. The Trainium skill (GPSIMD Engine Reference, "3.1 Elementwise — side-by-side cycle accounting") speaks against the move, and the trace agrees on the side: 812 ns against 268, a factor of three here where its measured case, an addition of 2048 columns, has two. The rival "head slow" had the mechanism with tiles at 0.6 to 1.1, but I gave it 0.21, and its 870 to 885 counted a slow head alone.
- **Batches 0 and 1, 106, measured 124.1.** The sizes of the pieces were near: a `hot_rows` call took 3.3, and a product 1.2, but `s0` 2.1 for 1.3. Batch 0 took 63.3 for 57.5: `s0` came 4 us late, and the rest 1.8 later still than "1.3 for 16 matmuls and 5.5 steps of 2.12". Batch 1 took 60.8 for 48.3, and there the failed step is the sum up to one meeting point, "DVE comes with 1 us of arrears and has to do, up to w4 in step 9". Its steps 3, 4, 6 and 11 took 5.7, 4.9, 5.7 and 7.7. The runs show in its place that the loss sits at many places, not at one: blocks on DVE delay takes, and PE stands for DVE 21.3 us instead of 6.1. Of 43.8 us of added work 31.4 became time (`no_tables`), half as idle time of PE and half as its busy time, of which 9.3 goes with a lower clock that the sum didn't have. The same work in a better order costs 12.9 less. My upper bound of 114 rested on "a DVE idle in front of every double job"; it left out the waits between double jobs and the clock.
- **"DVE's arrears absorbed, 96"** (0.12): nothing was absorbed. Even with no tables at all the two batches take 92.7.
- **Batches 2 to 15, +1; measured +9.0 in 3 to 13, +2.6 in 14.** I priced the gathers by POOL's idle time and by one cast beside them, citing the 1.98 of [rows 7] as a cast beside a scatter. It wasn't: on POOL's timeline of the kernel before, the two selects lie under that cast:

```profile
156.66 0.95 POOL L1180 DMA_INDIRECT x_sorted<-xin,posu  x1 [0.30 <-issue]
157.63 0.65 POOL L1164 TENSOR_SCALAR_AFFINE_SELECT S<-S 128x512 f32<-128x512 f32 x1
158.22 1.11 POOL L1167 TENSOR_SCALAR_AFFINE_SELECT S<-S 128x1024 f32<-128x1024 f32 x1
```

  The cast runs from 157.63 to 159.61. So a gather hurts not by itself but by what it pushes onto the cast, 0.41 a batch, and the lengthened wait brings the half clock twice as often, another 4.5 (six stretches for three, 1.5 each). The rule of the Trainium skill that I weighed (SBUF — State Buffer, "Who interferes with whom") holds for the select: casts of 0.43 take 0.82 beside one mask and 1.23 beside two. By the same section of the Trainium skill GpSimd needs that port for the descriptors of its transfers as well. If the gather held it for the whole of its issue, the cast beside it would have waited, and the trace differs: in `gather_b4` twelve casts stood fully beside a gather's issue and took 0.43.
- **The rival on the other side**, gathers in front of a mask with PE waiting: the place was right (`L1200` in front of the masks), the price was not 7.7 a batch but 0.41 and the clock.
- **The range** left out 899 because three terms missed on one side, and I treated their bounds as if one at a time could be reached.
- Batch 14's 2.6 goes with some 10 us at half clock for 3.4; what makes it there was not tried.

## What to carry to other kernels

Price an operation on another engine by a row of that operation there; if none is in the trace, keep both ends in the sum's range, and don't let a row of another operation with the same shape decide. Work added to an engine that others wait for is not hidden by its idle time: count the blocks that stand ahead of a take, cut long blocks up, and put what is long behind what is waited for. Here a schedule by these rules, with a second buffer for the tables to allow it, took 12.9 of the 31.4 us back. When GpSimd gets issues to make, look at which of its masks they push, and onto which cast.

## What the runs showed that was not expected

- A cast that meets selects ends 0.27 to 0.29 us behind the last of them, whether one or two lie on it: 159.61 behind 159.33 and, with one, 397.07 behind 396.79 in the kernel before, 379.38 behind 379.09 in the changed one. The issue of an indirect DMA on the same engine, 0.98 long, did not lengthen a cast in any of the twelve cases of `gather_b4`.
- A wait of TensorE that is 0.8 us longer in one step of twenty cost twice: once itself, once by a granted clock of 0.5 for 3.4 us behind it, in three to six of eleven batches. Both are gone with one number, 17.7 us in batches 3 to 13, and the kernel before had a part of it as well: its three stretches in batches 3 to 13 and 0.40 a batch.
- Parts of the program with the same instructions are the same to 0.02 us a step from batch to batch, so a table of steps, cut at the first instruction of each, finds a lost 0.4 us at once where sums of busy time show nothing (DVE 25.33 before and after).
